# Moving POOL's constants, additions, gathers and scatters, and adding unread products on TensorE

### Which function is being tuned?

```python
x = x + xattn0(layernorm(x), ctx)        # 16 heads of 8
x = x + ffn0(layernorm(x))               # 8 experts choose their tokens (top_k of 1024/8)
x = x + xattn1(layernorm(x), ctx, mask)
x = x + ffn1(layernorm(x))               # quantised gate, up and down
x = x + xattn2(layernorm(x), ctx)
x = x + ffn2(layernorm(x))               # argmax of 8 experts, relu(xn @ W1 + b1) @ W2 + b2 + its input
x = x + xattn3(layernorm(x), ctx)
y = layernorm(x)
for router in routers:                   # 4 rounds, 16 experts, 512 hidden
    w, idx = max(softmax(y @ router)), argmax(y @ router)
    y = w * (silu(y @ W1[idx]) @ W2[idx])
x = x + y
```

### Which lines change?

It does the following things.

- The masked keys of the first four tiles of the first attention are written by POOL in the middle of its constants, behind `row`, and no longer behind all of them.
- In the chain of the third feed-forward part the additions to x (the input of the experts, and their second bias) leave their place behind the first 8 gathers; they are four pieces behind scatters 4 to 7. The bias products for the upper half of the tiles are issued behind the row numbers and no longer ahead of them.
- In the four rounds of the last part, gather g of 12 waits, from g = 4 on, for the turn of group g - 4. Before, it waited from g = 8 on, for group g - 8. In the last round the token numbers are copied in three parts, and the scatters begin behind gather 8.
- Unread products are added: 16 in the last attention's beginning, 4 and 2 in the last tile of the second attention, 4 in each of 7 rounds of the search, and 16 more (20 for 4) ahead of the counts in the third feed-forward part; behind the row numbers there are 6 for 8.

```diff
--- before.py
+++ after.py
@@ -690,6 +690,8 @@
                 pe.wait_ge(S("x_combined"), 2)
             for n in range(2, 4):
                 project(wk, ctxT, n).then_inc(S("k_ps"), 1)
+            if L == 3:
+                unread(pe, 0, 16)
             turn(0)
             queries(0)
             queries(1)
@@ -717,6 +719,8 @@
                 phase(2 * i + 3, 0)
                 if ahead and L == 0:
                     mask_zeros(i + 1, 0)
+                if i == B - 1 and L == 1:
+                    unread(pe, 0, 4)
                 if i > 1:
                     out_transpose(i - 2)
                 phase(2 * i + 3, 1)
@@ -738,6 +742,8 @@
                 if i == 0 and L > 0:
                     pe.wait_ge(S("qa_ready"), n0 + 2)
                     unread(pe, 7, 2)
+                if i == B - 1 and L == 1:
+                    unread(pe, 0, 2)
                 if i > 0:
                     turn_outputs(i - 1)
             attend(B - 1, 1)
@@ -954,6 +960,8 @@
                 pe.wait_ge(S("enough"), r + 1)
                 pe.matmul(bank[4 + r % 2][:, 400 + r:401 + r], same[:, :], enough[:, :], start=True, stop=True
                           ).then_inc(S("digit_ps"), 1)
+                if r + 1 < len(BITS):
+                    unread(pe, 0, 4)
             pe.wait_ge(S("pick_step"), 1)
             pe.transpose(bank[4][:, P:2 * P], low.bitcast(F32).to_broadcast([P, P]), ident[:, :]
                          ).then_inc(S("pick_ps"), 1)
@@ -1536,18 +1544,21 @@
 
             for g in range(XG):
                 gather(g)
-            flat = lambda t: t.rearrange("p b d -> p (b d)")
-            pool.tensor_tensor(flat(x[:, :, :]), flat(x[:, :, :]), flat(xn[:, :, :]), ALU.add).then_inc(S("x_plus"), 1)
-            pool.wait_ge(S("x_plus"), 1)
-            for n, bias in enumerate((hs, hT)):
-                pool.wait_ge(S("bias_copied"), n + 1)
-                xv = flat(x[:, 4 * n:4 * n + 4, :])
-                pool.tensor_tensor(xv, xv, bias[:, :], ALU.add).then_inc(S("x_plus"), 1)
+
+            def plus(n):
+                xv, xnv = (t[:, 4 * (n % 2):4 * (n % 2) + 4, :].rearrange("p b d -> p (b d)") for t in (x, xn))
+                if n > 1:
+                    pool.wait_ge(S("x_plus"), n - 1)
+                    pool.wait_ge(S("bias_copied"), n - 1)
+                pool.tensor_tensor(xv, xv, (xnv, xnv, hs[:, :], hT[:, :])[n], ALU.add).then_inc(S("x_plus"), 1)
+
             pool.wait_ge(S("tok_ready"), k.route + 1)
             for g in range(k.nb):
                 scatter(g)
                 if g + XG < k.nb:
                     gather(g + XG)
+                elif g < k.nb - XG + 4:
+                    plus(g - (k.nb - XG))
 
         def pool_layer(pool, link, li):
             k = LAY[li + 1]
@@ -1564,34 +1575,47 @@
 
             def gather(g):
                 q = ORDER[g]
-                if g >= XG:
-                    pool.wait_ge(S("xsT_ps"), chain_group(li, g - XG) + 1)
+                if g >= 4:
+                    pool.wait_ge(S("xsT_ps"), chain_group(li, g - 4) + 1)
                 pool.indirect_dma_start(rows[:, g, :], None, rows_from[li][:, :],
                                         bass.IndirectOffsetOnAxis(rowi[:, q:q + 1], 0)
                                         ).then_inc(S(f"rows_in{g % XG}"), 16)
 
+            def numbers(g0):
+                for g in range(g0, g0 + 4):
+                    pool.wait_ge(S(f"rows_in{g % XG}"), rows_in(li, g))
+                link(pool, pool.tensor_copy(tok[:, g0:g0 + 4], rows[:, g0:g0 + 4, 2 * D]))
+
+            def scatter(g):
+                pool.wait_ge(S("y_ready"), chain_group(li, g) + 1)
+                pool.indirect_dma_start(out.rearrange("b p d -> (b p) d"), bass.IndirectOffsetOnAxis(tok[:, g:g + 1], 0),
+                                        rows[:, g, 0:D], None, bounds_check=B * P - 1, oob_is_err=False
+                                        ).then_inc(S("rows_out"), 16)
+
+            last = li == NT - 1
             for g in range(NG):
                 if g == 2:
                     pool.wait_ge(S("w3_ready"), li + 1)
                     pool.tensor_tensor(wg[:, 0:nt, :, :], groupn[:, 0:nt, :].unsqueeze(3).to_broadcast([P, nt, NG, 3]),
                                        w3[:, 0:nt, :].unsqueeze(2).to_broadcast([P, nt, NG, 3]), ALU.mult
                                        ).then_inc(S("wg_ready"), 1)
+                if last and g == 8:
+                    numbers(0)
                 gather(g)
+                if last and g >= 8:
+                    scatter(g - 8)
+            if last:
+                numbers(4)
+                numbers(8)
+                for g in range(4, NG):
+                    scatter(g)
+                return
             for g in range(NG - XG, NG):
                 pool.wait_ge(S(f"rows_in{g % XG}"), rows_in(li, g))
-            if li < NT - 1:
-                link(pool, pool.tensor_scalar(padded[:, :], rows[:, :, 2 * D], PAD_ID - 0.5, 100.0, ALU.is_ge, ALU.mult))
-                pool.tensor_tensor(erevn, erev[:, :].unsqueeze(1).to_broadcast([P, NG, E16]),
-                                   padded[:, :].unsqueeze(2).to_broadcast([P, NG, E16]), ALU.add
-                                   ).then_inc(S("pads_marked"), 1)
-                return
-            link(pool, pool.tensor_copy(tok[:, :], rows[:, :, 2 * D]))
-            tokens_out = out.rearrange("b p d -> (b p) d")
-            for g in range(NG):
-                pool.wait_ge(S("y_ready"), chain_group(li, g) + 1)
-                pool.indirect_dma_start(tokens_out, bass.IndirectOffsetOnAxis(tok[:, g:g + 1], 0),
-                                        rows[:, g, 0:D], None, bounds_check=B * P - 1, oob_is_err=False
-                                        ).then_inc(S("rows_out"), 16)
+            link(pool, pool.tensor_scalar(padded[:, :], rows[:, :, 2 * D], PAD_ID - 0.5, 100.0, ALU.is_ge, ALU.mult))
+            pool.tensor_tensor(erevn, erev[:, :].unsqueeze(1).to_broadcast([P, NG, E16]),
+                               padded[:, :].unsqueeze(2).to_broadcast([P, NG, E16]), ALU.add
+                               ).then_inc(S("pads_marked"), 1)
 
         def dve_slots(dve, link, nt, E, rank, totals):
 
@@ -1702,7 +1726,7 @@
                 for d in range(2, 2 * GD):
                     if ready[d] == t:
                         dve_stage(dve, -1, d)
-            dve.wait_ge(S("x_plus"), 3)
+            dve.wait_ge(S("x_plus"), 4)
             dve_values(dve, 3)
 
             def add(n):
@@ -1876,7 +1900,7 @@
                 ins.then_inc(S("xnT_ps"), 1)
             unread(pe, 5, 3)
             pe_logits(pe, k, rw[:, 1, :], E8)
-            unread(pe, 2, 4)
+            unread(pe, 2, 20)
             pe_counts(pe, k, E8)
             for b in range(B):
                 ins = pe.matmul(bank[6 + b // 4][0:E8, P * (b % 4):P * (b % 4) + P], ohb[:, E8 * b:E8 * b + E8],
@@ -1884,12 +1908,14 @@
                 if b % 4 == 3:
                     ins.then_inc(S("ohT_ps"), 1)
             pe.wait_ge(S("b2_folded"), 1)
-            for b in range(B):
-                pe.wait_ge(S("ohT_copied"), b // 4 + 1)
-                ins = pe.matmul(bank[6 + b // 4][:, P * (b % 4):P * (b % 4) + P], ohT[:, P * b:P * b + P], b2p[:, :],
-                                start=True, stop=True)
-                if b % 4 == 3:
-                    ins.then_inc(S("bias_ps"), 1)
+            def biases(n):
+                pe.wait_ge(S("ohT_copied"), n + 1)
+                for b in HALVES[n]:
+                    ins = pe.matmul(bank[6 + n][:, P * (b % 4):P * (b % 4) + P], ohT[:, P * b:P * b + P], b2p[:, :],
+                                    start=True, stop=True)
+                ins.then_inc(S("bias_ps"), 1)
+
+            biases(0)
             pe.wait_ge(S("lane1_ready"), 1)
             pe.wait_ge(S("tokg_ready"), k.route + 1)
             for n in range(2):
@@ -1899,7 +1925,8 @@
                     ins = pe.matmul(bank[4][:, 256:256 + NG], lane1[:, :, b], tokg[:, b, n, :],
                                     start=False, stop=b == B - 1 and n == 1)
             ins.then_inc(S("tok_ps"), 1)
-            unread(pe, 2, 8)
+            biases(1)
+            unread(pe, 2, 6)
             pe.wait_ge(S("bias_copied"), 2)
             pe_tokens(pe, -1, 0, xsg[:, 0, :])
             for t in range(k.nb + 2):
@@ -2136,6 +2163,7 @@
             pool.tensor_scalar(groups[:, :], iot[:, 0:NG], OWN / P - GS, None, ALU.add)
             pool.tensor_scalar(far[:, :], iot[:, 0:E16], -float(SB), float(SB * (E16 - 1)), ALU.mult, ALU.add)
             pool.tensor_copy(row[:, :], iotp[:, :])
+            pool_attention(pool, 0, range(KB))
             pool.tensor_scalar(blank[:, 0, :], iot[:, 0:NG], float(P), float(B * P), ALU.mult, ALU.add)
             pool.tensor_copy(blank[:, 1, :], iotp[:, 0:1].to_broadcast([P, NG]))
             pool.tensor_scalar(jrow[:, :], iot[0:1, 0:NB], float(SB), None, ALU.mult)
@@ -2155,8 +2183,9 @@
```

(5 more changed lines are left out.)

### What did one profiled run look like?

One profiled execution on the slowest core, in us unless ns is written; L12 is line 12 of the kernel. 1 busy time (PEld: TensorE's weight loads), 2 busy tenths in 40 slices (PEclk: granted clock), 3 DMA queues, 4 the chain that ended last, 5 costly groups with the idle time before them and its releaser, 6 DMA issues.

```text
span 776.1 us, 17648 instructions
## 1 busy us (share of the span) xinstructions
PE 645.2 (83%) x7060; PEld 392.9 (51%) x7060; DVE 471.0 (61%) x1274; ACT 302.1 (39%) x509; POOL 211.7 (27%) x282
## 2 busy tenths in 40 slices
PE   6789992699999889988976968899799699799694
PEld 3355662378355542746643544665265365365252
DVE  5457658685478678845465744545565565565571
ACT  3123332011334327244423653442375375375362
POOL 6313031210410016141026443101600600600633
PEclk9679996599899789999986998999999899899898
DMA  6920016002300000000001134001311311311300
GB/s 147 304 93 2 2 29 217 11 18 84 133 2 3 1 1 0 1 1 2 3 27 28 26 127 136 2 2 55 77 51 43 76 53 41 76 51 43 77 25 13
DMA packets 44361, 40.41 MB, mean 52 GB/s; under 512 B 12043, under 2 KB 35759, under 8 KB 44152
## 3 DMA queue, kind: packets, MB, share of 16 engines
q1 hardware_dynamic: 39368, 29.87, 12.4%
q0 software_dynamic: 3584, 8.76, 4.6%
q10 hardware_dynamic: 1328, 0.66, 0.3%
HBM read 30.71 MB, written 8.81 MB: 51 GB/s over the span
## 4 chain that ended last, share of the span: by engine, by line
PE 45%; issue 19%; DVE 17%; POOL 8%; ACT 6%; DMA 3%; another core or an unknown queue 1%; DVEq 0%; ACTq 0%; POOLq 0%
PE psum L588 7%; PE psum L598 5%; POOL scr L1569 3%; ACT scr L359 3%; PE psum L564 3%; PE psum L532 3%; PE psum L1857 2%; PE psum L1833 2%; PE psum L793 2%; PE psum L659 2%; DVE Mp L455 2%; PE psum L633 2%; PE psum L647 2%; PE psum L1333 2%; DVE ind L450 1%
## 5 line engine op out<-in xcount | busy, mean ns | idle before, releaser
L359 ACT ACTIVATE scr<-psum 128x1024 f32<-128x1024 f32 x64 | 65.6, 1025 | 102.7 <-PE psum L598 64.3
L1447 ACT ACTIVATE b1r<-big 128x512 f32 x160 | 87.5, 621 | 37.4 <-DVE be L1620 30.3
L588 PE MATMUL psum<-scr 32*128 32x256 f32 x512 | 92.4, 450 | 11.1 <-ACT scr L359 4.7
L455 DVE TENSOR_REDUCE Mp<-psum 128x8 f32<-128x1024 f32 x64 | 77.5, 1223 | 34.9 <-PE psum L588 15.5
L598 PE MATMUL psum<-Qa,scr 32*128 32x128 f32 x1024 | 95.3, 305 | 1.2 <-ACT scr L359 0.6
L532 PE MATMUL psum<-fill,identb 128*128 128x512 bf16 x281 | 76.1, 412 | 0.2
L598 PEld LDWEIGHTS psum<-Qa,scr 32*128 32x128 f32 x1024 | 70.4, 193 | 5.7 <-ACT scr L359 2.1
L1757 DVE COPY scr<-psum 128x512 f32<-128x512 f32 x48 | 33.2, 692 | 62.1 <-PE psum L1843 47.4
L335 POOL TENSOR_TENSOR scr<-KT,hmask 128x256 f32<-128x256 f32 x64 | 38.1, 613 | 118.2 <-PE psum L598 73.6
L588 PEld LDWEIGHTS psum<-scr 32*128 32x128 f32 x512 | 40.0, 193 | 45.7 <-issue 29.4
L1843 PEld LDWEIGHTS psum<-ident,scr 128*128 128x128 f32 x232 | 25.8, 147 | 54.8 <-issue 30.2
(11 more groups left out here) (408 smaller groups left out, 1287.1 us busy)
## 6 DMA issues: line engine op xcount, KB each, us to landing
y_d<-scr SPq DMA_DIRECT2D x36, 130.0 KB, 2.1
big<-in_L_ffn_W SPq DMA_DIRECT2D x2, 2048.0 KB, 9.5
big<-in_L_ffn_W SPq DMA_DIRECT2D x8, 512.0 KB, 9.1
big<-in_L_ffn_W SPq DMA_DIRECT2D x1, 4096.0 KB, 13.5
b1r<-in_L_ffn_b SPq DMA_DIRECT2D x1, 2048.0 KB, 9.8
scr<-y_d,rowi POOLq DMA_INDIRECT x36
scr<-in_ctx SPq DMA_DIRECT2D x1, 512.0 KB, 5.2
x<-in_x ACTq DMA_DIRECT2D x1, 512.0 KB, 5.9
```

Of the source, the lines that this page charges most:

```text
L359: act.activation(PT[i % 2][:, c, :], pair(WU), ACT.Exp, scale=SCALE).then_inc(S(f"exp{c}"), 1)
L455: dve.tensor_reduce(Mp[:, HC * c:HC * c + HC, DH:DH + 1], pair(2 * c).rearrange("p (j k) -> p j k", j=HC), AX.X, ALU.max, negate=True).the ...
L588: ins = pe.matmul(bank[2 * c + s // 2][:, 2 * P * n:2 * P * n + 2 * P], QT[rows, c, i, :], Km[rows, i % KB, c, :, :].rearrange("p v k -> p ...
L1447: ins = act.activation(W2d[d % len(W2d)][:, F * u:F * u + F], W2[k.layer][:, bass.ds(e * F, F)], ACT.Copy)
```

### How long did it take before?

| | |
|---|---|
| median of 3 runs | 778.11 us (777.57 to 778.23) |
| the profiled execution's own time | 777.82 us |
| its span in the profile | 776.1 us |
| mean granted clock | 0.911 |
| busy: PE, PE weight load | 645.2 us (83%), 392.9 us (51%) |
| busy: DVE, ACT, POOL | 471.0, 302.1, 211.7 us |
| chain that ended last: PE, issue, DVE, POOL | 45%, 19%, 17%, 8% |

### What did the forecast say?

The prediction took PE to set the pace of most stages, with the change acting mainly where PE is kept waiting. Its terms: 778.1 - 4.5 - 11 - 4 + 0.5 = 759.1 us, range 746 to 771 us.

### Did it help?

The kernel now needs 3.1% less time.

The changed kernel takes 750.91 us (median of 10 runs, 746.73 to 754.61) where the kernel before takes 774.84 us (median of 10, 769.44 to 778.23). The ratio is 0.9694, with a 95% interval of 0.9659 to 0.9728: 23.7 us less. Every time and ratio here is of fast runs; a single run of the variant with added gathers was slow and is left out.

The account below looks back on a forecast made before the run.

Parts of the forecast that it names:

- the stall in the four rounds: Near the start of each of the last four chains: half the stall goes, 2.75 us x 4 = 11 us gained.
- the start: First attention: masked keys written behind `row` take up to 5.9 us out of the path; 4.5 us counted.
- the added products: Ahead of two cold stretches, at 145.68 and 407.01 us: they raise PE's clock, 2 us gained at each place.
- gathers 0 to 6 stay as they were: Four last rounds: new waits leave these gathers nearly in place and space the others by a group; half the stall counted.
- the engines' instructions arriving late behind the gathers' traffic: Four last rounds: reading of why all engines stumble together, about 5.5 us a round beyond a normal group.
- The last scatters wait for their rows as before: no gain there: Last scatters: they still wait for their rows, so no gain was counted.
- the queries need part of it: First attention: queries need part of the up to 5.9 us taken out of the path, so 4.5 us was counted.
- 0.5 lost: Attentions: added products may stand in front of needed ones, 0.5 us lost.
- The 2 us expected of the third feed-forward part: Bias products at 407.01 us: a raised clock, with half of the biases behind the row numbers, gains 2 us.

### Why was the prediction right?

The prediction of 759 us, with a range of 746 to 771 us, held the measured 750.91 us, and its three terms (the stall in the four rounds 11 us, the start 4.5 us, the added products 4 us) have the right order. It counted a gain of 19.0 us from 778.1 us; measured side by side, the kernel before takes 774.84 us and the gain is 23.7 us. The two largest terms were too small, and the reason given for the largest was wrong, so part of the closeness is luck.

**The main cause: runs of indirect DMAs from POOL hold up PE, and ACT and DVE with it.** Before the change, POOL issued the first 11 of the 12 gathers of a round in one run, 1.2 to 2.1 us apart. From about the eighth on, PE stopped in the middle of 32 products that wait for nothing, took them in bits of one to four, and ACT started up to 5 us after the end of the PE work that it waited for. The chain's third step (a step is the time from one group's first product to the next group's) took 8.5 or 8.6 us, and the fourth 4.2 to 4.6 us; in the kernel after, the longest step of a round takes 4.0 to 5.1 us and the one behind it 2.7 to 3.0 us. Part of that price is the clock: behind the pauses the granted clock was 0.52 (736 to 740 us), PE's lower level, and the next group's first products took 1.94 us where they take 1.07 us at 1.00 in the kernel after. With the new order of gathers and scatters alone the kernel ran 13.4 us faster (ratio 0.9827); with everything but that, 11.5 us faster. The two add up to 24.9 us beside the 23.7 us of the whole, within their intervals. With only the last four gathers of a round made to wait, so that a run ends after eight, it was already 11.5 us faster. With seven additional gathers in a row in the even middle of two rounds, whose data nothing used, the changed kernel ran 20.1 us slower, and in each of the two rounds one step took 12 us in place of 3.0.

**The size of that term.** The prediction counted half of the stall, 11 us for four rounds. The timed runs with this part alone gave 13.4 us and their trace 15.4 us; between the traces of the whole change it was 19.1 us (37.5, 37.8, 37.6 and 36.5 us became 32.1, 31.6, 32.7 and 33.9 us). It had reasoned that gathers 0 to 6 stay as they were and half of the trouble with them. The gathers did stay, but the pauses inside PE's products ended altogether: they came only from about the eighth gather on. What is left is one step of 4.0 to 5.1 us near the start of each round: DVE still waits 2.0 us, in three of the four rounds, for the sums of the weights, which PE has finished, and its copies of weights then stand ahead of the copy that PE needs.

**The reason given for the stall does not hold up.** The prediction read it as "the engines' instructions arriving late behind the gathers' traffic". Between 728 and 738 us of the kernel before, the stretch in which PE stopped in mid-run, this is the DMA traffic:

```profile
q0 software_dynamic: 307, 0.87, 35.7%
q14 instruction: 1, 0.01, 0.2%
```

No packet of q8, which by its volume (57 packets, 0.93 MB, over 14,000 PE instructions) is taken here for the queue with PE's instructions, moved there, yet PE went on with its products. Nor did one between 609 and 618 us of the run with seven added gathers, where PE paused as well, nor in the stalls of the first two rounds (553 to 562 and 611 to 620 us); in that of the third round one did. The DMA engines were busy with the gathers for 36% of the time, so on average they were not full either. The Trainium skill (Runtime: NRT & Kernel Launch, Instruction fetch mechanics) says that instructions come in blocks of 16 KiB, fetched ahead; the trace agrees with the size (0.93 MB over 57 packets is 16.3 KB each). So the step of the prediction that failed is this reason, though not its outcome: what couples POOL's indirect DMAs to PE's issue and signals was not found. That it is the run of them, and not the start of a chain or the direction of the transfer, is shown: gathers in a chain's middle and six scatters in a row both did it.

**"The last scatters wait for their rows as before: no gain there"** missed a coupling within the last round. With the gathers spaced and the scatters left alone, the last gather is late, the token numbers are late, and six scatters go out in one run: that round took 41.2 us. With the scatters moved forward too it took 33.3 us. In timed runs this is not shown as a gain: 13.4 us with the scatters moved, 11.8 us without, inside the intervals of both. The forward scatters may have a small price, since they share POOL with the last gathers: in the last round of the kernel after, two steps took 3.7 and 3.9 us in place of 2.7.

**The start.** Counted as 4.5 us of the 5.9 us that POOL's constants stood in the way; the constants' move alone gave 7.4 us (ratio 0.9905, 0.9878 to 0.9932). The step that was mis-sized is "the queries need part of it": with that move alone DVE's first pass over the scores began at 24.99 us in place of 30.55 us, 5.6 us earlier, so next to nothing of the 5.9 us was lost to the queries. Another 2 us came by the second tile, and all 7.8 us stayed to the last exponentials, which moved from 104.1 to 96.3 us. The extra 2 us go with the clock: from 35 to 41 us PE was granted 0.50 before and 1.00 with the constants moved, and four-product pieces of that stretch took 0.64 us before and 0.39 us then. That need not come with the move each time: in another run with the constants moved, the granted clock from 35 to 41 us was 0.50 again, and the last exponentials began 2.2 us later, at 98.5 us.

**The added products.** Counted as 4 us gained and 0.5 lost. By subtraction (11.5 us for everything but the rounds, 7.4 us for the constants) they, the biases and the moved additions are worth about 4 us, with an uncertainty as large; no run took them alone. One place shows: behind the third chain the turn and four projections took these two pieces before,

```profile
464.95 1.26 PE psum L674 x4
466.88 3.62 PE psum L564 x4
```

and these after, with 16 unread products ahead of them:

```profile
451.07 1.11 PE psum L674 x4
452.85 2.00 PE psum L564 x4
```

The granted clock of this stretch (before 458 to 476 us, after 443 to 462 us) rose from 0.81 to 1.00.

```profile
458.00:476.00 18.00, 12.62 (x48) 5.59 (x47) 9.58 (x36) 5.21 (x8) 9.21 (x12) 0.81 0.79 262
```

```profile
443.00:462.00 19.00, 16.53 (x80) 8.00 (x78) 10.49 (x37) 6.01 (x10) 9.93 (x13) 1.00 0.77 252
```

These are the windows view of before and of after: stretch, length, busy time and count of PE, weight loads, DVE, ACT and POOL, then granted clock, DMA share and GB/s.

The 2 us expected of the third feed-forward part did not come: from the first addition to the logits to the first group's products the chain took 12.5 us in both traces (403.55 to 416.01 us and 389.09 to 401.62 us). Half of the biases went behind the row numbers, and the first gather indeed is issued 4.8 us ahead of the first group's products, where it had been 3.6 us. But PE then does these biases and the unread products before it turns the first group, as the chain of waits of after shows:

```profile
396.35 2.00 PE psum L1914 x8
398.35 2.67 PE psum L532 x6
401.02 0.23 PE psum L1890
```

Six unread products at 0.445 us each, twice the 0.217 us that one takes at the higher level (18 took 3.90 us in the kernel before, at 539 us), stand on the path that the move had shortened.

### What carries over to other kernels?

Treat POOL's indirect DMAs as something that other engines feel: tie each to the consumer that needs it a few steps later, rather than issuing all that buffers allow. Here breaking the run after eight gathers (11.5 us) gave as much as tying each to the group four ahead (11.8 us). When one such stream is spaced, look for what waits on its end; a second run may form there, as the scatters did.

In a trace, the sign is an engine that stops inside a row of instructions without waits, while others idle on "remote", a releaser that the profile can't name, although the work they wait for is done. When the releaser's end is printed and the waiter starts microseconds later, ask what else was being issued at that time.

### What was unexpected of the hardware?

- Six scatters in a row, 1.3 us apart, held up PE as 11 gathers did, from the third scatter on: the 32 output products that take 1.08 us otherwise were spread from 735.58 us to beyond 740.92 us.
- Seven additional gathers, which POOL issued from 606.62 to 615.2 us, held up one step of the chain by 9.1 us (12.1 in place of 3.0). Nothing read what they fetched.
- The pauses also cost clock: behind them the granted clock was 0.52 for 4 us of the last round, while in the kernel after, without pauses, it was 1.00 through the same part of the chain.
- Traces of the same head of the program differ: round 1 began at 548.4, 542.3, 548.4 and 548.0 us in four kernels whose code is equal up to there. A gain of a few us ahead of round 1 can't be read from one pair of traces.
